# Value convolution of a gated delta-rule layer: diagonal matmuls on TensorE, with one tap added by VectorE in PSUM for five of eight chunks

**Profiler page.** How to read it: one execution, slowest core, us unless ns; L and a number is a source line. 1 busy time by engine, 2 the same in 40 slices (tenths; PEclk the granted TensorE clock), 3 DMA queues, 4 the chain that set the end, 5 groups by cost and what they waited for, 6 DMA issues and landing times.

```text
span 276.6 us, 5893 instructions; the slowest of 8 cores (273.3 to 276.6 us)
## 1 busy us (share of the span) xinstructions
PE 232.3 (84%) x2324; PEld 205.6 (74%) x2324; DVE 181.1 (65%) x395; ACT 162.1 (59%) x378; POOL 95.9 (35%) x112
## 2 busy tenths in 40 slices
PE   7788949781779168969899999999999998899883
PEld 5557838671667156759799999999999997679673
DVE  0022899999979992460541581248479988989872
ACT  1024794776341952864451822254599599998994
POOL 0010188800000000000452350312324997999930
PEclk9999986898659759997999999999999999999998
DMA  7999999800000000000495000000360001700001
GB/s 131 301 326 308 343 319 302 311 10 2 0 2 1 0 2 2 5 2 0 121 264 226 2 1 2 0 2 0 43 265 2 0 4 16 138 4 0 2 0 39
DMA packets 7403, 24.22 MB, mean 88 GB/s; under 512 B 896, under 2 KB 2880, under 8 KB 6608
## 3 DMA queue, kind: packets, MB, share of 16 engines
q1 hardware_dynamic: 7376, 23.85, 29.0%
HBM read 23.55 MB, written 0.29 MB: 86 GB/s over the span
## 4 chain that ended last, share of the span: by engine, by line
PE 32%; ACT 11%; DVE 5%; issue 2%; ACTq 0%; DVEq 0%
PE ps_layers L1027 10%; PE ps_layers L1039 9%; ACT scratch L1485 5%; PE ps_layers L1013 3%; DVE scratch L1581 2%; PE ps_layers L1262 2%; PE ps_layers L997 2%; ACT scratch L1452 1%; PE ps_layers L1340 1%; PE ps_layers L136 1%; PE ps_layers L977 1%; PE ps_layers L984 1%; PE ps_layers L1363 1%; PE ps_layers L119 1%; PE ps_layers L1293 1%
## 5 line engine op out<-in xcount | busy, mean ns | idle before, releaser
L1485 ACT ACTIVATE scratch<-scratch 128x124 f32<-128x124 f32 x128 | 39.0, 391 | 3.0 <-DVE scratch L1581 2.2
L1581 DVE TENSOR_TENSOR_SCAN scratch<-scratch,ps_layers 128x512 f32<-128x512 f32 x32 | 37.4, 1205 | 1.4 <-PE ps_layers L1340 0.6
L1146 POOL TENSOR_TENSOR scratch<-scratch 128x512 f32<-128x512 f32 x16 | 20.0, 1273 | 47.2 <-DVE scratch L1120 43.7
L690 DVE SCALAR_TENSOR_TENSOR scratch<-scratch,vec 128x256 f32<-128x256 f32 x72 | 30.2, 485 | 4.0 <-ACT scratch L542 3.5
L1645 POOL MEMSET scratch<- 128x48 f32 x1 | 0.1, 148 | 77.5 <-POOLq L278 77.5
L395 PE MATMUL ps_layers<-scratch 128*128 128x256 f32 x96 | 26.0, 431 | 0.6 <-DMA scratch<-in_Wkqv 0.6
L366 POOL TENSOR_SCALAR scratch<-scratch 128x1 f32<-128x1 f32 (+30 forms) x31 | 19.4, 627 | 16.3 <-ACT scratch L598 13.5
L395 PEld LDWEIGHTS ps_layers<-scratch 128*128 128x128 f32 x96 | 20.6, 220 | 4.4 <-DMA scratch<-in_Wkqv 1.0
L1671 POOL TENSOR_TENSOR scratch<-scratch,w_up_early 128x512 f32<-128x512 f32 x16 | 17.5, 1105 | 10.1 <-DVE scratch L1581 10.1
L1120 DVE SCALAR_TENSOR_TENSOR scratch<-scratch,ps_layers 128x512 f32<-128x512 f32 x16 | 10.3, 683 | 14.6 <-ACT scratch L1071 14.6
L1459 POOL TENSOR_TENSOR scratch<-scratch 128x512 f32<-128x512 f32 x17 | 18.5, 1093 | 0.0
(11 more groups left out here) (245 smaller groups left out, 541.1 us busy)
## 6 DMA issues: line engine op xcount, KB each, us to landing
scratch<-in_Wkqv SPq DMA_DIRECT2D x1, 3072.0 KB, 18.8
scratch<-in_x_and_W SPq DMA_DIRECT2D x4, 512.0 KB, 8.0
w_up_early<-in_W_up SPq DMA_DIRECT2D x4, 512.0 KB, 20.6
w_down_early<-in_W_down SPq DMA_DIRECT2D x4, 512.0 KB, 22.4
scratch<-in_W_up SPq DMA_DIRECT2D x4, 512.0 KB, 9.6
scratch<-in_W_down SPq DMA_DIRECT2D x4, 512.0 KB, 11.5
scratch<-in_Wg SPq DMA_DIRECT2D x1, 1024.0 KB, 21.5
scratch<-in_Wo SPq DMA_DIRECT2D x1, 1024.0 KB, 24.6
```

The costliest lines, as they stand in the source:

```text
L690: dve.scalar_tensor_tensor(own, padded[n % 2][:, kind * SEQ:(kind + 1) * SEQ, j:j + L], tap_weight(kind, n, j), own, ALU.mult, ALU.add).th ...
L1146: pool.tensor_tensor(self.gated[s % GATED], self.gated[s % GATED], self.shares_sb[i][:, e:e + 1].broadcast_to([P, FC, P]), ALU.mult).then_ ...
L1485: a = act.activation(out[:, c, :, 1:L], self.delta[i].rearrange("p c (q l) -> p c q l", l=L)[:, c, :, 1:L], ACT.Exp, scale=self.neg_a[:, w ...
L1581: dve.tensor_tensor_scan(state, self.factor[s % FACTORS].rearrange("p a b -> p (a b)"), self.input_bank(s), 0.0, ALU.mult, ALU.add).then_i ...
```

**Timings so far.**

| What | Value |
|---|---|
| Time, median of 3 | 279.63 us (279.60 to 279.92) |
| Profiled execution: its time, and the span of its slowest core | 278.42 us, 276.6 us |
| Spans of the eight cores | 273.3 to 276.6 us |
| Granted TensorE clock, mean of each core | 0.926 to 0.955 |
| TensorE, matmuls (PE), busy | 232.3 us, 84% |
| TensorE, weight loads (PEld), busy | 205.6 us, 74% |
| VectorE (DVE) busy | 181.1 us, 65% |
| ScalarE (ACT) busy | 162.1 us, 59% |
| GpSimd (POOL) busy | 95.9 us, 35% |
| VectorE, taps (L690), 72 instructions | 30.2 us busy |
| TensorE, projections (L395), 48 matmuls | 26.0 us busy |
| GpSimd, one product of 128 x 512 (L1459) | 1,093 ns |
| GpSimd's wait ahead of the first decay row (L366) | 13.5 us |

**Computes.**

```python
def _causal_dwconv(x, w, b):            # K = 4 taps, one filter per channel
    xc = jnp.transpose(x, (0, 2, 1))
    y = jax.lax.conv_general_dilated(xc, w, window_strides=(1,), padding=[(K - 1, 0)],
                                     dimension_numbers=('NCH', 'OIH', 'NCH'), feature_group_count=xc.shape[1])
    y = y + b[None, :, None]
    return jax.nn.silu(jnp.transpose(y, (0, 2, 1)))

def _forward(x, ...):
    q = _causal_dwconv(x @ Wq, qcw, qcb).reshape(Bb, Tt, H, DH)
    k = _causal_dwconv(x @ Wk, kcw, kcb).reshape(Bb, Tt, H, DH)
    v = _causal_dwconv(x @ Wv, vcw, vcb).reshape(Bb, Tt, H, DH)
    ...
    q = _rope(q, cos, sin)
    k = _rope(k, cos, sin)
    ...
    o = _delta_rule(q, k, v, alpha, beta, D_param)
    ...

h = _L0_tok_ref(x, ...)
h = h + _L0_attn_ref(_layernorm(h), ...)
h = h + _L0_ffn_ref(_layernorm(h), ...)
h = h + _L1_attn_ref(_layernorm(h), ...)
h = h + _L1_ffn_ref(_layernorm(h), ...)
```

**Change tried.** Only the value kind is touched; its convolution no longer passes through the tile `conv`. GpSimd multiplies the identity by the tap weights, which gives 32 diagonal matrices (8 chunks, 4 taps), in the memory of `w_down_early`. TensorE multiplies these with the shifted values of `padded` and sums them in the free quarter of the chunk's PSUM banks. For chunks 0, 6 and 7 it sums all four taps. For chunks 1 to 5 (`TAPPED`) it sums three, and VectorE adds the tap 2 in PSUM (`tap_v`). ScalarE then applies silu to the values straight from PSUM, in an instruction of its own (`silu_v`), with the bias. It no longer starts the convolution of the values. Keys and queries keep their six taps on VectorE. The first load of `W_down` now waits until the last of these convolutions is summed, and the loads behind it in SyncE's queue wait with it.

```diff
--- before.py
+++ after.py
@@ -257,7 +257,8 @@
     at = mem.used
     scores = part([P, 2 * L, SUBS, HEADS])
     padded = [part([P, 3 * SEQ, L + CONV - 1]) for _ in range(2)]
-    conv = [part([P, 3, N]) for _ in range(2)]
+    conv = [part([P, 2, N]) for _ in range(2)]
+    v_taps = mem.w_down_early[:].rearrange("p a b c -> p (a b c)").rearrange("p (n j c) -> p n j c", n=HC, j=CONV)
     acted = [part([P, 3, N]) for _ in range(2)]
     cosine, sine = part([P, 2, N]), part([P, 2, N])
     kq = [part([P, 2, N]) for _ in range(2)]
@@ -283,13 +284,13 @@
          v_turned, v_kept, scored, score_kept, decay_step, turned_back, k_step, k_rooted, a_step, g_step,
          low_step, solved_low, solved_high, own_turned, own_ready, low_ready, low_summed, low_kept, table_ready, g_summed,
          g_kept, ffn_first, ffn_first_kept, ffn_summed, o_summed, o_squared, q_kept, o_step, o_rooted,
-         o_normed, o_turned, o_acted, o_gated, out_summed, o_added) = named(nc, mem.ctx, (
+         o_normed, o_turned, o_acted, o_gated, out_summed, o_added, v_taps_ready, v_summed, v_acted, v_tapped) = named(nc, mem.ctx, (
              "cleared ab_summed ab_kept gate_act gate_dve projected raw_copied conv_step "
              "acted_ready cosined shuffled sined kq_ready q_squared lengths_summed v_turned "
              "v_kept scored score_kept decay_step turned_back k_step k_rooted a_step g_step low_step "
              "solved_low solved_high own_turned own_ready low_ready low_summed low_kept table_ready g_summed g_kept ffn_first "
              "ffn_first_kept ffn_summed o_summed o_squared q_kept o_step o_rooted o_normed o_turned o_acted "
-             "o_gated out_summed o_added"))
+             "o_gated out_summed o_added v_taps_ready v_summed v_acted v_tapped"))
         block = ctx.enter_context(nc.Block())
         V_BANK, E_BANK, SMALL_BANK = 4, 5, 7
         TURNED, LOW_V = 4, 4
@@ -298,7 +299,8 @@
 
         GATES_BESIDE = {HC - 2: range(2), HC: range(2, HC)}
         O_STEPS = 3
-        CONV_TAPS = 3 * (CONV - 1)
+        CONV_TAPS = 2 * (CONV - 1)
+        TAPPED = (1, 2, 3, 4, 5)
         PADS, CLEARED, FIRST_RAWS = 2, 4, 3
 
         def b(x):
@@ -346,6 +348,8 @@
                 sp.dma_start(w[:], dram[name]).then_inc(sem, 16)
             for e in range(EXPERTS // 2):
                 sp.dma_start(mem.w_up_early[:, e], dram["W_up"][:, e]).then_inc(loads.expert[e], 16)
+            sp.wait_ge(v_summed, HC)
+            for e in range(EXPERTS // 2):
                 sp.dma_start(mem.w_down_early[:, e], dram["W_down"][:, e]).then_inc(loads.expert[e], 16)
             for w, name in ((mem.w_in, "W_in"), (mem.w_x, "W_x"), (mem.w_dt, "W_dt"), (mem.w_out, "W_out")):
                 sp.dma_start(w[:], dram[name]).then_inc(loads.ssm, 16)
@@ -357,6 +361,13 @@
             pool.memset(decay, 0.0).then_inc(cleared, 1)
             pool.wait_ge(cleared, PADS + 1)
             pool.memset(diagonal(decay.rearrange("p a b -> p (a b)")), 1.0).then_inc(cleared, 1)
+
+            pool.wait_ge(loads.const, 16)
+            for n in range(HC):
+                w = cols["conv"] + (2 * HC + n) * (CONV + 1)
+                pool.tensor_tensor(v_taps[:, n], cst["ident"].unsqueeze(1).broadcast_to([P, CONV, P]),
+                                   vec[:, w:w + CONV].unsqueeze(2).broadcast_to([P, CONV, P]),
+                                   ALU.mult).then_inc(v_taps_ready, 1)
 
             pool.wait_ge(gate_act, 6)
             pool.wait_ge(cleared, CLEARED)
@@ -381,6 +392,8 @@
                 if c == 0:
                     pe.wait_ge(loads.g, 16)
                     pe.wait_ge(raw_copied, FIRST_RAWS + HC - 1)
+                if c == 2:
+                    pe.wait_ge(v_acted, HC)
                 for k in range(KD):
                     mm = pe.matmul(ps[:, c // 2, (c % 2) * N:(c % 2 + 1) * N], mem.w_g[:, k, c * P:(c + 1) * P],
                                    xn[:, k, :], start=(k == 0), stop=(k == KD - 1))
@@ -391,12 +404,23 @@
                 if n >= 2:
                     pe.wait_ge(raw_copied, FIRST_RAWS + n - 2)
                 for kind in range(3):
+                    if n >= 2 and kind == 2:
+                        pe.wait_ge(v_acted, n - 1)
                     for k in range(KD):
                         mm = pe.matmul(proj_banks(n)[:, kind * N:(kind + 1) * N] if n else first_bank(kind),
                                        mem.w_kqv[:, kind, k, n * P:(n + 1) * P], xn[:, k, :],
                                        start=(k == 0), stop=(k == KD - 1))
                     if n == 0 or kind == 2:
                         mm.then_inc(projected, 1)
+
+            def convolve_v(n):
+
+                pe.wait_ge(raw_copied, FIRST_RAWS + n)
+                pe.wait_ge(v_taps_ready, n + 1)
+                for j in (0, 1, 3) if n in TAPPED else range(CONV):
+                    mm = pe.matmul(proj_banks(n)[:, 3 * N:4 * N], v_taps[:, n, j],
+                                   padded[n % 2][:, 2 * SEQ:3 * SEQ, j:j + L], start=(j == 0), stop=(j == CONV - 1))
+                mm.then_inc(v_summed, 1)
 
             def compare(n):
 
@@ -421,6 +445,7 @@
                                        start=True, stop=True)
                 mm.then_inc(scored, 1)
 
+                pe.wait_ge(v_acted, n + 1)
                 if n:
                     pe.wait_ge(v_kept, n)
                 for s in range(SUBS):
@@ -438,9 +463,12 @@
             project(0)
             gate_inputs()
             project(1)
+            convolve_v(0)
             for n in range(HC + 1):
                 if n + 2 < HC:
                     project(n + 2)
+                if n + 1 < HC:
+                    convolve_v(n + 1)
                 if n:
                     compare(n - 1)
 
@@ -537,19 +565,24 @@
                 for kind in range(3):
                     sums = first_bank(kind)
                     act.wait_ge(projected, kind + 1)
-                    act.activation(padded[0][:, kind * SEQ:(kind + 1) * SEQ, CONV - 1:],
-                                   sums.rearrange("p (a l) -> p a l", l=L), ACT.Copy)
-                    act.activation(conv[0][:, kind], sums, ACT.Identity, bias=tap_weight(kind, 0, CONV),
-                                   scale=tap_weight(kind, 0, CONV - 1)).then_inc(raw_copied, 1)
+                    a = act.activation(padded[0][:, kind * SEQ:(kind + 1) * SEQ, CONV - 1:],
+                                       sums.rearrange("p (a l) -> p a l", l=L), ACT.Copy)
+                    if kind < 2:
+                        a = act.activation(conv[0][:, kind], sums, ACT.Identity, bias=tap_weight(kind, 0, CONV),
+                                           scale=tap_weight(kind, 0, CONV - 1))
+                    a.then_inc(raw_copied, 1)
 
             def raw(n):
                 act.wait_ge(projected, FIRST_RAWS + n)
                 if n >= 2:
                     act.wait_ge(conv_step, CONV_TAPS * (n - 1))
                     act.wait_ge(acted_ready, n - 1)
+                    act.wait_ge(v_summed, n - 1)
+                    if n - 2 in TAPPED:
+                        act.wait_ge(v_tapped, TAPPED.index(n - 2) + 1)
                 act.activation(padded[n % 2][:, :, CONV - 1:],
                                proj_banks(n)[:, 0:3 * N].rearrange("p (a l) -> p a l", l=L), ACT.Copy)
-                for kind in range(3):
+                for kind in range(2):
                     a = act.activation(conv[n % 2][:, kind], proj_banks(n)[:, kind * N:(kind + 1) * N], ACT.Identity,
                                        bias=tap_weight(kind, n, CONV), scale=tap_weight(kind, n, CONV - 1))
                 a.then_inc(raw_copied, 1)
@@ -559,8 +592,16 @@
                 if n >= 2:
                     act.wait_ge(sined, n - 1)
                     act.wait_ge(q_squared, n - 1)
+                act.activation(acted[n % 2][:, 0:2], conv[n % 2], ACT.Silu).then_inc(acted_ready, 1)
+
+            def silu_v(n):
+                if n in TAPPED:
+                    act.wait_ge(v_tapped, TAPPED.index(n) + 1)
+                act.wait_ge(v_summed, n + 1)
+                if n >= 2:
                     act.wait_ge(v_turned, n - 1)
-                act.activation(acted[n % 2], conv[n % 2], ACT.Silu).then_inc(acted_ready, 1)
+                act.activation(acted[n % 2][:, 2], proj_banks(n)[:, 3 * N:4 * N], ACT.Silu,
+                               bias=tap_weight(2, n, CONV)).then_inc(v_acted, 1)
 
             def square_q(n):
                 act.wait_ge(acted_ready, n + 1)
@@ -597,6 +638,7 @@
             act.wait_ge(gate_dve, 6)
             act.activation(ALPHA, LOGS, ACT.Exp).then_inc(gate_act, 1)
             act.preload_act_table(ACT.Silu)
+            silu_v(0)
             for n in range(HC):
                 silu(n)
                 if n >= 2:
@@ -604,6 +646,8 @@
                 if n + 2 < HC:
                     raw(n + 2)
                 square_q(n)
+                if n + 1 < HC:
+                    silu_v(n + 1)
```

(20 more changed lines are left out.)

**Effect.** The edit saved 1.1% of the run time.

| | before | with the change |
|---|---|---|
| Time, median of 4 | 279.77 us (279.60 to 280.02) | 277.0 us (275.67 to 286.07) |
| Ratio to before | | 0.989 (95% interval 0.985 to 0.994) |
| Profiled execution: its time, span of the slowest core | 278.42 us, 276.6 us | 276.4 us, 274.5 us |
| Spans of the eight cores | 273.3 to 276.6 us | 270.5 to 274.5 us |
| Granted TensorE clock, mean of each core | 0.926 to 0.955 | 0.953 to 0.969 |

The change makes the kernel about 1.1% faster: 3.0 us by the ratio, 2.8 us by the medians of four. The prediction was 274.6 us, in a range from 271.8 to 277.6. Executions in which the cores of a die show a lower granted clock than the others are left out of the ratio, here the one at 286.07 us (the median of the other three is 276.4 us), and such cores are left out where loops are compared.

A forecast was written before the change was run, and what follows sets the result against it. VectorE was taken to set the pace of the chunk loop: 4.0 + 2.5 + 0.8 = 7.3 us saved, less 2.3 us for TensorE's clock and fuller line, gives 5.0 us and 274.6 us, range 271.8 to 277.6.

The forecast's parts named there:

- The main cause of the gain: Loop over the chunks: VectorE sets the pace and loses 0.8 us in chunks 1 to 5, 1.25 in 6 and 7.
- the start of the loop: Chunks 0 and 1: VectorE was to lose about 0.8 us in each, part of chunk 0's taps waiting for ScalarE.
- TensorE's clock: Chunks 1 to 5: 2.3 us taken back for TensorE's partly low clock and 5.5 us a chunk against VectorE's 5.2.
- The rival of the prediction: Loop: TensorE at 1.2 GHz takes 8.0 us a chunk, three such chunks leave about 281.5 us; slower had chance 0.07.
- GpSimd's diagonals cost nothing: Loop: GpSimd makes the diagonals, about 8 x 1.1 us, in its 13.5 us of waiting, at no cost.
- The later load of W_down: W_down load: starting later costs nothing, as it has 60 us of slack.
- What went through to the end: Behind the loop: what follows hangs on the loop's end, so the whole gain of 5.0 us goes through.

**Why the time lay in the range although two steps of the sum were wrong.**

The prediction said: VectorE sets the pace of the loop over the chunks, so taking taps from it gives 7.3 us; TensorE's low clock and fuller line take 2.3 us back; the rest goes through to the end; 5.0 us in all, 274.6 us in a range from 271.8 to 277.6. The kernel became 2.8 us faster by the medians (279.77 to 277.0 us), 3.0 us by the ratio. The loop over the chunks became 3.9 us shorter (55.1 to 51.2 us, means of eight cores).

**The main cause of the gain.** VectorE sets the pace of the steady chunks before and after, and the change took three taps of each chunk from it and gave back one or none. The time from one chunk to the next fell from 5.99 us to 5.20 for four chunks with a tap in PSUM, and to 4.80 for two without, 5.4 us in all, where 5.7 were forecast. That step held: each tap taken away is worth 0.4 us of the chunk, and one added in PSUM costs as much (5.20 against 4.80 us). With one value matmul a chunk in place of three or four, these chunks took the same 5.2 and 4.8 us. So TensorE didn't set them.

**The step that failed most: the start of the loop.** The prediction gave chunk 0 and chunk 1 their share of the gain, 0.8 us each. In fact the stretch from ScalarE's copy of chunk 1 to the first rotation (VectorE's first shuffle) grew from 5.9 to 7.35 us. That is a miss of 3.0 us. VectorE waits 2.69 us before its first tap in PSUM. That tap needs TensorE's sums, and TensorE gets to them only after the projections of three chunks and the convolutions of two. TensorE was busy for 6.74 of the 7 us from 30 to 37 us. It has no slack there, as it runs ahead with projections while VectorE still has little to do. Chunk 0 had nothing to give either: before the change VectorE already waited for ScalarE between the taps of chunk 0 and those of chunk 1 (core 4 of the kernel before):

```profile
32.51 3.76 DVE L690 SCALAR_TENSOR_TENSOR scratch<-scratch,vec 128x256 f32<-128x256 f32 x9 [0.52 <-ACT scratch L553]
```

The runs show the stall from four sides:

- With chunk 1 convolved ahead of the projection of chunk 2, the stall went to chunk 2 (its interval became 7.5 us) and the loop gained only 0.4 us.
- With chunk 1 not tapped, VectorE waited 1.6 us at chunk 2 instead, and the loop took 50.3 us.
- With no chunk tapped, VectorE never waited for the sums, since ScalarE reads them and VectorE goes on. The start took 4.2 us, 3.2 less than with the change and 1.7 less than before (three taps of chunk 1, about 1.25 us, and ScalarE's start of the convolution, 1.01 us where it took 1.47), and the loop took 49.0 us against 51.2, although TensorE then set the chunks at up to 5.4 us.
- With VectorE slowed by 2.3 us just ahead of that wait (by GpSimd's products beside it), the loop stayed at 51.2 us.

So the tap that VectorE adds in PSUM saves TensorE 0.46 us a chunk and costs VectorE 0.48 us. In the steady chunks it is worth 0.9 us in all, but it makes an engine that works in order wait at the start for the one that is behind, and this costs 3.2 us. The change gains because the value convolution left VectorE, and without the tap the loop gains 2.3 us more. That this reaches the end is not shown: the kernel with no chunk tapped took 0.984 of the time before (0.978 to 0.990), which can't be told from the change's 0.989.

**The step that failed the other way: TensorE's clock.** The prediction took 2.3 us back, for two reasons: TensorE's clock was low in part (0.62 in one stretch, a projection of 4.44 us in one chunk), and a chunk was to cost TensorE 5.5 us against VectorE's 5.2. Neither cost anything in the steady chunks. With the change the granted clock is 1.00, that is 2.4 GHz, on all eight cores for the first 40 us from the first projection on, and every projection from chunk 3 on takes 2.76 to 2.77 us. And a chunk costs TensorE 5.0 us, not 5.5: that was its pace from projection to projection, without a gap, in the kernel with chunk 1 not tapped. Before, TensorE's clock had fallen while it waited for VectorE (13.5 us in all on the slowest core; with the change the same wait is 5.0 us). Two things shortened the waits, the shorter chunks and the new matmuls, and the runs do not part them: with one value matmul a chunk in place of three or four the clock was still 1.00 for 36 us, and fell only at the end of the loop (0.81 from 58 to 65 us). The Trainium skill (TensorE: Matmul & The Clock Gate, section on what is actually happening) says that the throttled state is the default and that activity releases it, and these runs agree. The low clock of an engine that mostly waited was no price for new work on it here. The rival of the prediction, TensorE falling to 1.2 GHz with the matmuls in line and 281.5 us, failed for this reason: no chunk of the steady part ran at that clock.

**GpSimd's diagonals cost nothing.** So the prediction said, and it held, but not as it was argued. The eight products ran into VectorE's first taps, and two of these took 1.06 and 1.26 us instead of 0.48 on the slowest core. It cost nothing since the start hangs on TensorE: on another core no tap was slowed, and its start was as long. With half of the products moved behind the gate values the first taps took 0.48 us again, four others 4.03 instead of 1.70, and the loop stayed the same. The later load of W_down also cost nothing: it started at 66.7 us, the first expert matmul, at 132.1 us, came straight behind the matmuls ahead of it, and those that read W_down waited for no load.

**What went through to the end.** The prediction let all of the loop's gain through. Of 3.9 us about 3 arrived: the loop began 0.2 us later, and from the last transpose of the solve (VectorE's work straight behind the loop, 23.4 us in both kernels) to the end the eight cores took 172.2 us before and 172.9 with the change. The difference lies in the first 30 us of that. There one stretch, from the second sum of squares to the first expert matmul, takes either 16.2 us or 17.8 to 17.9 us, before and after, and on five cores with the change it was the longer, on three before. The clock goes with it. Here are, of a core with 17.8 us and of one with 16.2, a window (start:end, length, busy time of PE, PEld, DVE, ACT and POOL, clock, share and GB/s of the DMA) and the same sixteen matmuls:

```profile
123.00:132.10 9.10, 8.32 (x70) 8.02 (x68) 1.50 (x6) 3.31 (x5) 2.10 (x6) 0.85 0.01 1
```

```profile
122.11 3.47 PE L536 MATMUL ps_layers<-scratch 128*128 128x128 f32 x16
```

```profile
121.60:129.80 8.20, 7.42 (x74) 7.11 (x72) 1.51 (x6) 3.94 (x7) 2.09 (x6) 1.00 0.13 25
```

```profile
121.44 1.95 PE L536 MATMUL ps_layers<-scratch 128*128 128x128 f32 x16
```

Both are cores of the same execution with the change, core 4 and core 1. The clock is 0.85 on the one and 1.00 on the other, and the matmuls take 3.47 and 1.95 us. Whether the change makes the longer form likelier can't be told: eight cores of one execution each are too few. Behind the first expert matmul nothing is given back: from there to the end it takes 141.4 to 142.5 us on all cores of both kernels.

In short: against the forecast the start of the loop lost 3.0 us, the steady chunks 0.3 and the rest of the kernel 0.9, while the 2.3 us that TensorE was to take back were not taken. The two large errors went opposite ways. Without the second one the time would have been about 279.3 us, outside the range. That it lay inside is luck.

**What to carry to other kernels.**

When work is split between two engines inside one result, the engine that finishes it waits for the one that began it, in order, with all else that stands in its line. Price that in the filling of the pipeline, where the engine that is to begin is busiest, and not only in the steady round. Here a split that was worth 0.9 us in the steady chunks cost 3.2 us at the start; leaving the whole sum to TensorE, with ScalarE to read it, made the loop 2.3 us shorter.

Read a low granted clock together with what the engine waits for. Here it waited for the engine that was about to be relieved, and with shorter chunks and more to do it had the full clock through the steady part.

**What the runs showed of the hardware.**

- A VectorE tap with two inputs in SBUF (128x256) takes 0.48 us alone and 1.06 or 1.26 us beside a GpSimd product of 128x512, which itself took up to 1.22 us instead of 1.04. The Trainium skill (SBUF — State Buffer, section on who interferes with whom) says that a VectorE instruction with two SBUF inputs contends with a GpSimd instruction that reads SBUF, and that whichever comes second is blocked. The trace agrees with that.
- GpSimd's short decay rows (L366, 31 operations of 128x1 to 128x31) cost VectorE's same taps nothing to be seen: six taps took 2.46 us beside them and 2.47 us when they were over. It was the rows that got longer. On core 7 of the kernel before, a row took 0.37 us beside VectorE's shuffle (one SBUF input), 0.69 us beside its taps and 1.31 us where it met an operation of 128x512 with two SBUF inputs (L711) and the taps behind it:

```profile
51.51 1.31 POOL L366 TENSOR_SCALAR scratch<-scratch 128x27 f32<-128x27 f32 x1
...
52.91 0.69 POOL L366 TENSOR_SCALAR scratch<-scratch 128x28 f32<-128x28 f32 x1
...
54.97 0.37 POOL L366 TENSOR_SCALAR scratch<-scratch 128x31 f32<-128x31 f32 x1
```

- VectorE's tap with one input and the output in PSUM took 0.48 us, as long as the one in SBUF (0.485 us).
